# Normalising the routed network's rows before the sign scaling, and taking row statistics earlier, one a step

### What is the reference?

```python
x = x + gat(ctx_512, layernorm(x), ...)         # two graph attention layers, 4 graphs, 8 heads
x = x + routed_ffn(layernorm(x), ...)           # the best eighth of the rows goes through an FFN
x = x + cross_attention(layernorm(x), ctx_512, ...)
x = x + gated_ffn(layernorm(x), ...)            # W_down is mixed with signs and a Hadamard matrix

def layernorm(x): return (x - mean(x)) / sqrt(var(x) + 1e-5)     # by row
def routed_ffn(x, Wr, br, W1, b1, W2, b2):      # x: 4 x 512 x 512
    logits = x @ Wr + br
    weights, idx = top_k(logits, 64)            # by graph
    fx = x[idx]
    return x.at[idx].add(softmax(weights) * (gelu(fx @ W1 + b1) @ W2 + b2))
```

### What does the change do?

The diff.

In the graph network the second graph's four row statistics move from two steps with two each to four steps with one each, later by three steps; their variances and inverse roots follow later. After the last addition to a graph's rows, the statistics for the routed network of the first three graphs are taken in that graph network's steps, every second step. The routed network aggregates the first two graphs at once, and takes statistics of the last graph only. ScalarE normalises all rows ahead of the sign groups. TensorE spreads the logits ahead of the mixing matmuls; two of the four groups now stand ahead of the first gather, one between the gathers and one after. The load of `ffn_w1` is issued one place earlier.

```diff
-def gat_step(nc, sem, d, x_res, ident, ident_ready):
+def gat_step(nc, sem, d, x_res, ident, ident_ready, next_stats):
...
-                if i == 5:
+                if i == 10:
                     root(1, GROUPS[1])
...
+            final_pair = [SEGMENTS.index((1, graph)) * GP + GP - 1 for graph in range(B)]
+
+            def next_statistics(graph, t):
+                dve.wait_ge(side_free, freed("back", final_pair[graph]))
+                tile = graph * NT + t
+                dve.bn_stats(next_stats[:, tile, :], x_res[:, tile, :])
...
-                if i in (2, 3):
-                    statistics(2 * i)
-                    statistics(2 * i + 1)
-                if i == 4:
+                if 5 <= i < 9:
+                    statistics(i - 1)
+                if i == 9:
                     variances(1, GROUPS[1])
-                if i == 7:
+                if i == 12:
                     inverse_roots(1, GROUPS[1])
...
+                for graph in range(B - 1):
+                    since = i - (PT * final_pair[graph] + BACK + SIDE_LAG)
+                    if since in (2, 4, 6, 8):
+                        next_statistics(graph, since // 2 - 1)
...
-        stats, mean_var = sb("r_stats", [P, T, 6]), sb("r_mean_var", [P, T, 2])
+        stats, mean_var = next_stats, sb("r_mean_var", [P, T, 2])
...
             down_weights.load(sp, 1)
+            sp.dma_start(ffn_w1[:, :, :], d["ffn_w1"]).then_inc(w1_loaded, 16)
             down_weights.load(sp, 2)
-            sp.dma_start(ffn_w1[:, :, :], d["ffn_w1"]).then_inc(w1_loaded, 16)
...
-            down_weights.matmuls(pe, 0)
             rows(0)
             rows(1)
-            for g in range(1, 4):
-                down_weights.matmuls(pe, g)
+            down_weights.matmuls(pe, 0)
+            down_weights.matmuls(pe, 1)
             gather(0)
+            down_weights.matmuls(pe, 2)
             gather(1)
+            down_weights.matmuls(pe, 3)
             turn(0)
             turn(1)
...
-            down_weights.sign(act, 0)
             normalize(0)
             normalize(1)
-            for g in range(1, 4):
-                down_weights.sign(act, g)
+            down_weights.sign(act, 0)
+            down_weights.sign(act, 1)
             act.dma_start(ffn_w2[:, :, :], d["ffn_w2"]).then_inc(w2_loaded, 16)
             add_y(0)
             copy_picks(0)
+            down_weights.sign(act, 2)
             add_y(1)
             copy_picks(1)
+            down_weights.sign(act, 3)
...
-            def statistics(p):
-                for tile in range(p * PT, (p + 1) * PT):
-                    dve.bn_stats(stats[:, tile, :], x_res[:, tile, :]).then_inc(stats_done, 1)
-                dve.wait_ge(stats_done, (2 * p + 1) * PT)
+            def aggregate(p):
                 for tile in range(p * PT, (p + 1) * PT):
                     dve.bn_aggr(mean_var[:, tile, :], stats[:, tile, :]).then_inc(stats_done, 1)
-                dve.wait_ge(stats_done, (2 * p + 2) * PT)
+                dve.wait_ge(stats_done, PT + p * (NT + PT))
...
-            statistics(0)
-            statistics(1)
-            dve.wait_ge(small_loaded, 96)
+            aggregate(0)
+            for tile in range(T - NT, T):
+                dve.bn_stats(stats[:, tile, :], x_res[:, tile, :]).then_inc(stats_done, 1)
+            dve.wait_ge(stats_done, PT + NT)
+            aggregate(1)
             affine(0)
             affine(1)
+            dve.wait_ge(small_loaded, 96)
             logits(0)
             logits(1)
```

More of the change, by code:

```diff
@@ L2256, in build @@
                                kcq=a["kcq"], wqr=a["wqr"], q_latent=q_latent),
-                 x_res, ident, ident_ready)
+                 x_res, ident, ident_ready, next_stats)
         shared = SharedRoom(nc, sem)
```

### What does the profiler show before the change?

The page is one execution under the profiler, slowest core; times in us unless marked ns, Lnnn a source line. Parts: engine busy times, 40 slices in busy tenths (PEclk is TensorE's granted clock), DMA queues, the critical chain, the costliest instruction groups (busy, mean ns, idle before and its releaser), DMA issues. The chain is left out here.

```text
span 1969.0 us, 25282 instructions
## 1 busy us (share of the span) xinstructions
PE 1840.8 (93%) x8708; PEld 1343.1 (68%) x8708; DVE 1314.6 (67%) x2725; ACT 989.7 (50%) x2084; POOL 855.1 (43%) x577
## 2 busy tenths in 40 slices
PE   5899879997698899899999999999899999999999
PEld 2444434443474677688878887888678888888887
DVE  7988999988514676677877877788644444444444
ACT  5888879886630555555555555565332121212121
POOL 0456556755010444555675576557323222222322
PEclk7999999999799899999999999999999999999999
DMA  5413121312822555465546554645210101010102
GB/s 172 120 58 97 50 77 54 102 52 84 315 101 67 160 177 145 140 169 151 149 137 196 150 145 134 192 143 163 102 36 17 32 17 33 17 32 17 33 0 86
DMA packets 84269, 202.95 MB, mean 103 GB/s; under 512 B 9648, under 2 KB 35504, under 8 KB 77360
## 3 DMA queue, kind: packets, MB, share of 16 engines
q1 hardware_dynamic: 82224, 194.19, 32.8%
q10 hardware_dynamic: 1920, 7.14, 1.0%
HBM read 119.77 MB, written 31.20 MB: 77 GB/s over the span
## 5 line engine op out<-in xcount | busy, mean ns | idle before, releaser
L1463 POOL TENSOR_SCALAR x_expo<-x_expo,x_rsums 128x512 f32<-128x512 f32 x256 | 401.5, 1575 | 361.7 <-DVE x_rsums L1738 360.2
L1634 ACT ACTIVATE x_expo<-x_score_ps,x_neg_max 128x512 f32<-128x512 f32 x256 | 176.6, 690 | 208.1 <-DVE x_neg_max L1733 208.0
L1997 POOL TENSOR_TENSOR f_z_low<-f_z,f_z_high 128x512 fp32r<-128x512 f32 x64 | 83.2, 1300 | 416.5 <-ACT f_z_high L2122 416.5
L2197 DVE SCALAR_TENSOR_TENSOR f_z<-f_up_ps,f_scale_now,f_silu 128x512 f32<-128x512 f32 x64 | 48.1, 752 | 306.3 <-PE f_up_ps L2046 306.1
L378 PEld LDWEIGHTS g_turn_ps<-ident,g_expo 128*128 128x128 f32 x1024 | 116.2, 145 | 161.6 <-DVE g_probs_t L585 124.8
L1812 DVE TENSOR_TENSOR x_probs_low<-x_turn_ps,x_probs_high 128x512 fp32r<-128x512 f32 x256 | 176.3, 689 | 56.3 <-ACT x_probs_high L1669 55.4
L476 ACT ACTIVATE g_expo<-g_expo,g_neg_max 128x512 f32<-128x512 f32 x256 | 182.8, 714 | 51.5 <-DVE g_neg_max L644 51.3
L378 PE MATMUL g_turn_ps<-ident,g_expo 128*128 128x128 f32 x1024 | 166.2, 290 | 35.3 <-DVE g_probs_t L585 31.1
L1570 PE MATMUL x_out_ps<-x_o_now,x_latent_high 128*128 128x512 f32 x512 | 192.1, 416 | 4.3 <-DVE x_res L1826 2.3
L585 DVE COPY g_probs_t<-g_turn_ps 128x512 f32<-128x512 f32 x256 | 174.7, 683 | 26.2 <-PE g_turn_ps L378 24.8
L1733 DVE TENSOR_REDUCE x_neg_max<-x_score_ps 128x1 f32<-128x512 f32 x256 | 169.7, 684 | 32.0 <-PE x_score_ps L1480 30.4
(11 more groups left out here) (274 smaller groups left out, 4184.5 us busy)
## 6 DMA issues: line engine op xcount, KB each, us to landing
x_k_stack<-x_made SPq DMA_DIRECT2D x128, 256.0 KB, 4.9
x_o_now<-o_split SPq DMA_DIRECT2D x24, 1024.0 KB, 5.1
g_neigh<-score_rows SPq DMA_DIRECT2D x64, 256.0 KB, 3.1
x_q_stack<-x_made SPq DMA_DIRECT2D x128, 128.0 KB, 2.3
x_w_now<-w_split SPq DMA_DIRECT2D x24, 640.0 KB, 4.2
o_split<-x_o_now SPq DMA_DIRECT2D x8, 1024.0 KB, 8.0
f_raw<-in_up_gate SPq DMA_DIRECT2D x16, 512.0 KB, 3.8
w_split<-x_w_now SPq DMA_DIRECT2D x8, 640.0 KB, 4.6
```

The costliest lines, as they stand in the source:

```text
L1463: pool.tensor_scalar(expo[:, n % NE, :], expo[:, n % NE, :], rsums[:, n % 8:n % 8 + 1], None, ALU.mult).then_inc(probs_ready, 1)
L1634: act.activation(expo[:, n % NE, :], score_ps[n % 2][:, :], ACT.Exp, bias=neg_max[:, n % 8:n % 8 + 1], accum_out=sums[:, n % 8:n % 8 + 1]) ...
```

### How fast was the old version?

| | |
|---|---|
| time, median of 3 runs | 1971.2 us |
| time of the profiled execution | 1970.83 us |
| its span | 1969.0 us |
| TensorE matmul busy | 1840.8 us (93%) |
| VectorE busy | 1314.6 us (67%) |
| ScalarE busy | 989.7 us (50%) |
| GpSimd busy | 855.1 us (43%) |

### What happened to the run time?

Run time stayed within half a per cent, down by 0.28%.

The changed kernel takes 1964.59 us (median of 12 runs, 1961.36 to 1970.25), beside 1969.16 us (12 runs, 1967.02 to 1972.47) for the kernel before on the same chip. The ratio is 0.9972, with a 95% interval of 0.9963 to 0.9982, so the change saves about 5.5 us (0.0028 x 1969.16; by the interval 3.5 to 7.3 us). The profiled execution took 1964.83 us, its span 1963.0 us instead of 1969.0.

The account below looks back on a forecast made before the run. VectorE was taken as the limit at the routed network's start, with normalising held behind four signs on ScalarE. The terms -9.7 - 2 + 5.5 = -6.2 us gave 1965.0 us, range 1960.5 to 1969.5.

Parts of the forecast that it names:

- the routed network's start: Routed network, up to the hidden layer: it begins near 538.7 us instead of 548.39, about -9.7 us.
- the graph network's start: Graph network: VectorE no longer waits 2.40 us for the second graph's rows, paired statistics are spread; about -2 us.
- the moved statistics: Graph network: twelve statistics moved there from the routed network's start cost +5.5 us in all.
- The small loads: Routed network's start: issued by 485.9 us, they should hold the logits to about 489.5 us.
- The last sign group: Routed network: a sign group of about 4 us follows the second gather, of 7.4 us, before the hidden layer.
- the sixteen dot products: Routed network's logits: they end near 501 us instead of 510.5, 9.5 us earlier.
- the first eight: Graph network, where VectorE is busy 39.96 of 40 and 58.87 of 60 us: 0.6 us each, about 5 us.
- the last four: Graph network: the last four moved statistics meet some slack on VectorE and cost about 0.5 us.

### Why was the prediction right?

The forecast was 1965.0 us (1960.5 to 1969.5), as a sum of -9.7 us at the routed network's start, -2 us at the graph network's start and +5.5 us for the moved statistics: 6.2 us less than before. The kernel took 1964.59 us, 5.5 us less than before by the ratio. The three terms, measured, are -8.2, -2.2 and +5.2 us, together -5.2. That the time itself came out within 0.4 us is partly luck: the forecast counted from 1971.2 us, the median of three runs, and the kernel before took 1969.16 us beside the changed one. The savings, 6.2 and 5.5 us, are what to compare.

The main cause of the gain is the order on ScalarE: the rows are normalised before the first four sign scalings of the down weights. Below, times in the routed network count from its start (ScalarE's table load). Put alone on the kernel before, the new order, with TensorE's order fitted to it, let normalising start at 11.80 instead of 16.67 us, brought the hidden layer from 66.84 to 62.52 us and the kernel to a ratio of 0.9981 (0.9966 to 0.9996). With the order put back in the changed kernel, normalising again waited to 12.70 us instead of 4.55, the hidden layer began 4.9 us later, and the ratio to the kernel before was 1.0004 (0.9989 to 1.0020): no gain was left. ScalarE's and TensorE's order were never run apart, so the share of ScalarE is read from the start of normalising in the traces.

The pieces that the traces give add up in every run, within the interval of its time (us against the kernel before):

| on the kernel before | graph network's start | hidden layer's start | early statistics | sum | measured |
|---|---|---|---|---|---|
| spread statistics alone | -2.2 | +0.4 | | -1.8 | -2.4 (-5.1 to +0.4) |
| new order alone | | -4.3 | | -4.3 | -3.7 (-6.7 to -0.8) |
| the change without early statistics | -2.2 | -4.5 | | -6.7 | -4.7 (-7.9 to -1.6) |
| the change with the old order | -2.2 | -3.3 | +5.2 | -0.3 | +0.8 (-2.2 to +3.9) |
| the change | -2.2 | -8.2 | +5.2 | -5.2 | -5.5 (-7.3 to -3.5) |
| the change, small loads first | -2.2 | -10.7 | +5.2 | -7.7 | -8.5 (-11.4 to -5.5) |

The +0.4 us in the first row, where the routed network is that of before, is scatter between two profiles.

The term of the routed network was right in its mechanism and 1.5 us too large (hidden layer at 58.62 us, where the forecast had 57.15; the steps it lists add up to 0.2 us less than that). Two of its steps were mis-sized in that direction:
- The small loads, all of which the dot products for the logits wait for, were taken to hold them to about 8.0 us; they held them to 9.8 us. The trace of the kernel before had shown it: the last of these loads was issued at 485.44 and took 6.2 us to land, which gives 491.6 and not the 489.5 of the forecast. They were queued behind 1 MB of down weights. With the small loads queued first, the first dot product started at 6.8 us, the hidden layer 2.5 us sooner, and the kernel took 1961.42 us, a ratio of 0.9957 (0.9942 to 0.9972), which the time alone doesn't tell from the changed kernel's 0.9972.
- The last sign group was taken at about 4 us between the second gather and the turns of the one-hot matrices. It took 5.6 us: the second gather ends at 531.15 (it starts at 523.84 and takes 7.31 us), the turns start at 536.73, and in between ScalarE waits 2.38 us for a store of mixed weights out of the buffer that it is to write.

One step was too dear in the forecast: the sixteen dot products were priced at the pace of before, one in 0.70 us. That was ScalarE's pace, whose normalising they followed tile by tile. In the changed kernel every row is ready ahead of its dot product (the last row at 498.39, its dot product at 501.69), and they run one in 0.61 us.

The graph network's start gave 2.2 us in the traces, where 2 us were forecast: the first copy of its softmax reciprocals comes at 42.4 to 42.6 us in the five profiles with the spread statistics, at 44.6 and 44.9 us in the two without. In the time of the kernel with the spread alone, 0.9988 (0.9974 to 1.0002), it isn't clear, and near 230 us the scatter of the profiles covers it; that it lasts to the end rests on the sums.

The moved statistics cost 5.2 us in the graph network, where 5.5 us were forecast, but this agreement is luck. The forecast priced the first eight, which fall where VectorE is full, at about 5 us, and the last four, which were to meet some slack, at 0.5 us. The first eight cost 3.2 us (1.2 and 2.05), the last four 1.95 us. There was little slack: in the kernel before VectorE is busy 21.14 of the 22 us from 450 to 472 us.

What the forecast did not separate is what the moved statistics bring: without them the hidden layer began only 3.7 us later, because the dot products of the changed kernel wait for the small loads and not for the scales. By the stages this part loses about 1.5 us. In the time it can't be told: without the early statistics the ratio was 0.9976 (0.9960 to 0.9992), with them 0.9972 (0.9963 to 0.9982). With the small loads first the hidden layer began at 56.10 us, 6.2 us sooner than without early statistics (62.32), more than the 5.2 us that these cost. No run has the small loads first and no early statistics, but there the loads had landed by 488.7, ahead of normalising at 490.30, so that their place should be worth nothing (an estimate from that trace).

The spans of the two profiles, 1969.0 and 1963.0 us, differ by 6.0 us. That is not a finer measurement than the ratio: the lead was 7.1 us at the cross attention's first softmax, 4.35 us after two stretches of a lower TensorE clock that only the changed kernel's execution had, and 6.0 us at the end, after one at 1426 to 1446 us (granted clock 0.94) that only the execution before had.

### What carries over to other kernels?

Where one engine serves a critical chain and an independent job, look at what stands ahead of the chain in its instruction order: here four signs held back normalising and all that follows it, and moving them, with TensorE's order, was most of the gain. When work is moved out of a stage's start, ask what waits next there: the early statistics freed 7.25 us in front of a load that gave back only 3 us, and they had to be paid where the same engine was full. Where an engine waits for small loads at the start of a stage, try them ahead of the megabyte in their queue: here six loads of 0.5 to 256 KB, and the hidden layer began 2.5 us sooner. A total that agrees with the forecast doesn't show that its parts do: cut the stretch and price each part.

### What did the hardware show?

The same pause on TensorE is followed by a lower clock in one execution and not in another. The code of this stretch is the same in both kernels. The timelines of TensorE show it in the cross attention, first the kernel after, then the kernel before:

```profile
735.62 2.08 PE L1544 MATMUL x_side_ps<-x_wo_t,x_kckv 128*128 128x512 f32 x2 [1.41 <-DVE x_w_now L1784]
```

```profile
743.08 1.12 PE L1532 MATMUL x_side_ps<-x_wo_t,x_kckv 128*128 128x512 f32 x2 [1.41 <-DVE x_w_now L1772]
```

The stages behind these pauses, again after and before (the third number from the right is the granted clock):

```profile
735.00:739.00 4.00, 3.38 (x11) 2.25 (x11) 1.20 (x2) 1.02 (x2) 0.06 (x1) 0.57 0.00 0
```

```profile
742.40:746.40 4.00, 3.32 (x17) 2.53 (x18) 1.99 (x4) 2.16 (x5) 0.21 (x2) 1.00 0.02 4
```

Both waited 1.41 us for VectorE. In the changed kernel the clock is then at 0.57 of full speed over 4 us, mostly the lower level of 1.2 GHz, and the two matmuls take 2.08 us; before it stays at 2.4 GHz and they take 1.12 us. This stretch cost about 1.6 us of the lead (7.48 us at the softmax ahead of it, 5.91 us after it). The Trainium skill, page "TensorE: Matmul & The Clock Gate", section "What's actually happening", says that the monitor behind the gate runs freely and does not begin anew with a kernel, so that the number of slow matmuls at a kernel's start varies from run to run. These two traces fit that in the middle of a kernel; that it is the reason here is not shown.

Runs of one kernel differ by up to 10.6 us here (31 runs of the kernel before, 1965.17 to 1975.72 us), and the clock goes with it: the mean granted clock was 0.980 in the shortest of them and 0.973 in the longest.

The last small load of the routed network, issued with 1 MB ahead of it in its queue, landed after 6.2 us before and 5.9 us after; with that megabyte put behind it, after 3.4 us. The Trainium skill, page "DMA: Bandwidth & Descriptors", section "Queues, rings and completion order", says that each DMA engine takes the descriptors of a queue in order, and these landing times agree.
